# A sorting front end on one core: all units merged to 256 keys, the layers within 32 wires as 32x32 tiles

### What is the reference?

```python
x3 = x.reshape(B, M, F)                                   # 4, 4096, 256
corr = jnp.einsum('bmf,bnf->bmn', x3, x3) / F
s = -jnp.sort(-corr, axis=-1)
ranks = jnp.round(jnp.linspace(1.0, M - 1, NB_POOLS)).astype(jnp.int32)
pooled = jnp.take(s, ranks, axis=-1)
...
x = x + pooled
t = layernorm(x)
...
for ei in range(NUM_EXPERTS):
    g = jnp.where(topk_i == ei, w, 0.0).sum(-1)
    hh = jax.nn.gelu(t @ W1[ei] + b1[ei], approximate=False)
    out = out + g[..., None] * (hh @ W2[ei] + b2[ei])
```

### What does the change do?

All 8 units are merged to 256 keys by the front end, 8 x 36 = 288 ticks per pair, and VectorE's list of stages begins at runs of 256. The 13 ticks whose layers stay within 32 wires are 8 products of 32x32 instead of 4 of 64x64 each; they use 8 of the 16 tiles of TensorE's array, in two sets that alternate from tick to tick and from slot to slot. The slots run 2 ticks behind one another instead of 10, so that all three are in such ticks at about the same time, and the FFN pieces of TensorE stand at fixed spots in that stretch, one after every third tick of the list. Two buffers of one unit each (`extra`) take the first unit of the second and the second unit of the third pair of a body of three pairs, which VectorE's first stage reads in place of that part of `fresh`. ScalarE's queue issues the load of the next pair's rows right after the last corr. To make room, one slot's buffer is shared with constants used before the loop.

```diff
+QUARTER = 32
+WITHIN_32 = 13
+
...
+def small_tiles(first_set):
+
+    blocks, out = quarters(LAYERS[0]), []
+    for n in range(1, WITHIN_32 + 1):
+        which = (n + first_set) % 2 if n < WITHIN_32 else 0
+        new, nets, products = {}, [], []
+        for k in range(2):
+            for q in range(4):
+                rows = blocks[q, k]
+                items = in_rows(LAYERS[n], {w for m in rows for w in m[1:]})
+                nets.append(matrix(LAYERS[n - 1], rows, items, False))
+                to = q ^ (which + 2 * k)
+                new[to, k] = items
+                products.append((q * QUARTER, QUARTER, k, 0, QUARTER, to * QUARTER, k))
+        assert all((m == nets[0]).all() for m in nets)
+        blocks = new
+        out.append((np.concatenate([nets[0]] * 4), products))
+    return halves(blocks), out
...
-SORT_PLAN = ([(x, PLAIN_AT_64) for x in LAYERS[1:SORT32 + 5]] + [(LAYERS[SORT32 + 5], LATER_64)]
+SORT_PLAN = ([(x, PLAIN_AT_64) for x in LAYERS[WITHIN_32 + 1:SORT32 + 5]] + [(LAYERS[SORT32 + 5], LATER_64)]
              + [(x, LATER_64) for x in LAYERS[SORT32 + 6:SORT32 + 10]]
              + [(x, LATER_128) for x in LAYERS[SORT32 + 10:-1]])
-LAST_PLAN = [(LAYERS[-1], LATER_128)]
 MERGE_PLAN = ([(LAYERS[-1], CROSS_SIDES), (MEET, CROSS_SIDES)] + [(halving(256, k), CROSS_SIDES) for k in (64, 32)]
...
-SORTED, SORT_TICKS = plan_of(SORT_PLAN, ROWS_16, PLAIN_AT_64, LAYERS[0], False)
-LAST_ROWS, LAST_TICKS = plan_of(LAST_PLAN, SORTED, LATER_128, LAYERS[-2], True)
+SMALL_ROWS, SMALL_TICKS = small_tiles(0)
+OTHER_ROWS, OTHER_TICKS = small_tiles(1)
+assert SMALL_ROWS == OTHER_ROWS
+SORTED, SORT_TICKS = plan_of(SORT_PLAN, SMALL_ROWS, PLAIN_AT_64, LAYERS[WITHIN_32], False)
 MERGED_ROWS, MERGE_TICKS = plan_of(MERGE_PLAN, SORTED, LATER_128, LAYERS[-2], True)
...
-MERGED_UNITS = 6
-PLAIN_UNITS = UNITS - MERGED_UNITS
-LO = MERGED_UNITS * UNIT_KEYS
...
 CORR_AT = net_of(CORR_NET)
-SORT_PART = [("corr", CORR_AT, False)] + ticks_of_net(SORT_TICKS)
-PLAIN_TICKS = SORT_PART + (ticks_of_net(LAST_TICKS) + [("wires", (net_of(LAST_WIRES_NET), LAST_WIRES_NET.shape[1] // WIRES),
-                                                       False)] if PLAIN_UNITS else [])
-MERGED_TICKS = SORT_PART + ticks_of_net(MERGE_TICKS, 1) + [
+TICKS = [("corr", CORR_AT, False)]
+for (net_, here), (same, there) in zip(SMALL_TICKS, OTHER_TICKS):
+    assert (net_ == same).all()
+    first_ = net_of(net_)
+    TICKS.append(("tile", (placed(here, first_), placed(there, first_)), False))
+TICKS += ticks_of_net(SORT_TICKS) + ticks_of_net(MERGE_TICKS, 1) + [
     ("wires", (net_of(MERGED_WIRES_NET), MERGED_WIRES_NET.shape[1] // WIRES), False)]
...
-BEHIND = 10
+BEHIND = 2
...
-                    self.entries += [(r, u, t) for t in range(len(ticks))]
+                    self.entries += [(r, u, t) for t in range(len(TICKS))]
...
+assert len(TICKS) % 2 == 0 and BEHIND % 2 == 0
...
+H_BODY = SLOTS * BODY
+EXTRA = {(1, 0): 0, (2, 1): 1}
+
+
+def kept_in(r, u):
+
+    return ("extra", EXTRA[r, u]) if (r, u) in EXTRA else ("main", u)
+
+
+def pairs_since_used(r, u):
+
+    return next(n for n in range(1, BODY_PAIRS + 1)
+                if any(kept_in((r - n) % BODY_PAIRS, v) == kept_in(r, u) for v in range(UNITS)))
...
+DEV_AFTER, TURN_AFTER = 30, 90
+QUIET = range(3, 16)
+SPOTS = [SLOTS * (j * len(TICKS) + t) + SLOTS - 1 for j in range(BODY // len(TICKS)) for t in QUIET]
+PIECES = ["turn", "table"] + [(what, e, n) for e in range(EXPERTS) for what in ("up", "down") for n in range(HC)]
...
+def first_spots():
+
+    apart = [len(PIECES) + 1] * (BODY_PAIRS - 1)
+    assert sum(apart) + len(PIECES) <= len(SPOTS)
+    for first in range(2 * len(SPOTS)):
+        found_ = [first + sum(apart[:r]) for r in range(BODY_PAIRS)]
+        if all(spot(n) >= last_wires(r + 1) + TURN_AFTER for r, n in enumerate(found_)):
+            return found_
...
+    for r, first in enumerate(first_spots()):
+        put(on_act, last_wires(r + 1) + DEV_AFTER, r, "deviation")
+        times = {}
+        for n, what in enumerate(PIECES):
+            h = spot(first + n)
+            put(on_pe, h, r, what)
+            if what in ("turn", "table"):
+                put(on_act, h + 2, r, what)
+            elif what[0] == "up" and what[2] % 2:
+                for m in (what[2] - 1, what[2]):
+                    put(on_act, h + (m % 2 + 1 if what[2] == 1 else m % 2), r, ("hidden", what[1], m))
+            elif what[0] == "down" and what[2] == HC - 1:
+                put(on_act, h + 1, r, ("out", what[1]))
+                times[what[1]] = h + 1
+            if what == "table":
+                times["table"] = h + 2
...
-    out, p = [], WIRES
+    out, p = [], 2 * WIRES
...
+    z0 = sb("z0", [P, UNIT_GROUPS * 2 * P], F32)
+    in_bf = z0[:].bitcast(BF16)
...
+    extra = sb("extra", [P, 2, 2, UNIT_KEYS], F32)
...
-                    load_rows(i + 1)
...
                 elif how == "tile":
-                    for half, chunk, first, width, to, to_bank in at:
-                        rr = slice(half * HALF, (half + 1) * HALF)
+                    for row, height, chunk, first, width, to, to_bank in at[s % 2]:
+                        rr = slice(row, row + height)
                         last = nc.tensor.matmul(bank[to:to + width, to_bank, :], b.net[rr, first:first + width],
                                                 flat[rr, chunk * BANK:(chunk + 1) * BANK], start=True, stop=True)
...
+                    for r, back, what in ON_PE.get(h, ()):
+                        pair = (body - back) * BODY_PAIRS + r
                         if not isinstance(body, int) or 0 <= pair < PAIRS - 2:
-                            ffn_piece(pair, place)
+                            ffn_piece(pair, what)
...
+            def first_stage(r, target, g, p):
+
+                at = g * M
+                kept = [u for u in range(UNITS) if kept_in(r, u)[0] == "main"]
+                runs = [[kept[0]]]
+                for u in kept[1:]:
+                    if u == runs[-1][-1] + 1:
+                        runs[-1].append(u)
+                    else:
+                        runs.append([u])
+                for u in range(UNITS):
+                    if u not in kept:
+                        here = slice(at + u * UNIT_KEYS, at + (u + 1) * UNIT_KEYS)
+                        compare(b.extra[:, kept_in(r, u)[1], g, :], target[:, here], p, p)
+                for run in runs:
+                    here = slice(at + run[0] * UNIT_KEYS, at + (run[-1] + 1) * UNIT_KEYS)
+                    last = compare(fresh[:, here], target[:, here], p, p)
                 return last
...
                         if s == 0:
-                            last = compare(fresh[:, here], target[:, here], p, k)
-                        elif s == FIRST_MERGE:
-                            old, new = slice(here.start, min(edge, here.stop)), slice(max(edge, here.start), here.stop)
-                            if old.start < old.stop:
-                                last = compare(source[:, old], target[:, old], p, k)
-                            if new.start < new.stop:
-                                last = compare(fresh[:, new], target[:, new], p, k)
-                        elif (p, k) == (1024, 1024):
-                            last = bring_together(source, target, h)
+                            last = first_stage(in_body, target, h, p)
...
                 act.wait_ge(fe_ready[s], body * BODY + (n + 1))
+                if found(r, u, t) == LAST_CORR[r] and (not isinstance(pair, int) or pair + 1 < PAIRS):
+                    act.dma_start(rows[:], b.xnt_d[:, :, bass.ds((pair + 1) * (2 * P), 2 * P)]).then_inc(rows_in, 16)
...
-                if how == "corr" and u >= PLAIN_UNITS:
+                if how == "corr":
                     for m in range(2):
...
-                elif how == "corr":
-                    last = nc.scalar.activation(flat, bank, ACT.Abs, bias=b.cst[:, C_LIFT:C_LIFT + 1],
-                                                scale=1.0 / D)
                 elif how == "wires":
-                    if not (isinstance(body, int) and body == 0 and r == 0):
-                        read = 1 if u < PLAIN_UNITS else FIRST_MERGE + 1
-                        act.wait_ge(sorted_, ((pair - 1) * N_FULL + read) * 2)
-                    to, at = (fresh_high, u * UNIT_KEYS) if u < PLAIN_UNITS else (
-                        fresh_low, (u - PLAIN_UNITS) * UNIT_KEYS)
-                    last = nc.scalar.activation(to[:, :, at:at + UNIT_KEYS], bank, ACT.Copy, bias=-1.0)
+                    since = pairs_since_used(r, u)
+                    if not (isinstance(pair, int) and pair < since):
+                        act.wait_ge(sorted_, ((pair - since) * N_FULL + 1) * 2)
+                    where, at = kept_in(r, u)
+                    to = fresh_both[:, :, at * UNIT_KEYS:(at + 1) * UNIT_KEYS] if where == "main" else b.extra[:, at]
```

(174 more changed lines are left out.)

4 lines of the change are left out of this document (1 added, 3 removed).

### What did one profiled run look like?

The page is one execution under the profiler, slowest core; times in us unless marked ns, Lnnn a source line. Parts: engine busy times, 40 slices in busy tenths (PEclk is TensorE's granted clock), DMA queues, the critical chain, the costliest instruction groups (busy, mean ns, idle before and its releaser), DMA issues. The chain is left out here.

```text
span 27253.3 us, 491046 instructions
## 1 busy us (share of the span) xinstructions
PE 23361.7 (86%) x190703; PEld 10379.9 (38%) x190704; DVE 25006.6 (92%) x23993; ACT 19254.4 (71%) x25707; POOL 2495.3 (9%) x1536
## 2 busy tenths in 40 slices
PE   2679999999999999999999999999999999944483
PEld 2443333333333333333333333333333333323483
DVE  8875999999999999999999999999999999994435
ACT  1668777777777777777777777777777777736710
POOL 0004883000000000000000000000000000005600
PEclk6899999999999999999999999999999999976655
DMA  2000000000000000000000000000000000001104
GB/s 91 15 17 2 7 7 7 7 6 7 13 7 7 7 6 7 7 6 6 13 7 7 7 6 7 7 7 13 7 7 7 6 7 7 7 5 17 15 10 152
DMA packets 409727, 375.60 MB, mean 14 GB/s; under 512 B 185732, under 2 KB 367504, under 8 KB 405712
## 3 DMA queue, kind: packets, MB, share of 16 engines
q1 hardware_dynamic: 340498, 312.44, 3.6%
q0 software_dynamic: 49024, 10.52, 0.5%
q10 hardware_dynamic: 17984, 21.50, 0.2%
HBM read 188.60 MB, written 155.66 MB: 13 GB/s over the span
## 5 line engine op out<-in xcount | busy, mean ns | idle before, releaser
L1717 ACT ACTIVATE z<-psum 128x1024 f32<-128x1024 f32 x10684 | 10852.2, 1079 | 1359.7 <-PE psum L1453 1339.6
L1453 PE MATMUL psum<-z,net 64*64 64x512 f32 (+1 forms) x99136 | 11155.4, 602 | 155.5 <-ACT z L1717 116.8
L1616 DVE TENSOR_TENSOR arena<-arena 128x1024 f32<-128x1024 f32 (+17 forms) x5824 | 10361.4, 1779 | 429.9 <-ACT arena L1713 381.4
L1617 DVE TENSOR_TENSOR arena<-arena 128x1024 f32<-128x1024 f32 (+17 forms) x5824 | 10357.9, 1778 | 0.0
L1717 ACT ACTIVATE cst<-psum 128x1024 f32<-128x1024 f32 x5316 | 5754.0, 1082 | 649.0 <-PE psum L1453 641.7
L1453 PE MATMUL psum<-cst,net 64*64 64x512 f32 (+1 forms) x49344 | 5874.4, 602 | 99.1 <-ACT cst L1717 64.5
L1453 PEld LDWEIGHTS psum<-z,net 64*64 64x64 f32 (+1 forms) x99136 | 2817.4, 125 | 6637.0 <-issue 6501.9
L1447 PE MATMUL psum<-rows,arena 128*128 128x256 f32 x8192 | 2063.4, 409 | 1083.7 <-ACT arena L1713 1003.4
L1976 POOL DMA_INDIRECT arena<-table_d,arena x752 | 776.5, 1033 | 20757.1 <-DVE arena L1900 20543.8
L1453 PEld LDWEIGHTS psum<-cst,net 64*64 64x64 f32 (+1 forms) x49344 | 1403.1, 125 | 3320.1 <-issue 3253.7
L1447 PEld LDWEIGHTS psum<-rows,arena 128*128 128x128 f32 x8192 | 1633.4, 204 | 1705.8 <-issue 1029.8
(11 more groups left out here) (252 smaller groups left out, 13455.0 us busy)
## 6 DMA issues: line engine op xcount, KB each, us to landing
y_d<-ys SPq DMA_DIRECT2D x256, 256.0 KB
arena<-y_d SPq DMA_DIRECT2D x64, 1024.0 KB, 5.5
arena<-in_x SPq DMA_DIRECT2D x34, 512.0 KB, 5.1
x<-in_x SPq DMA_DIRECT2D x65, 256.0 KB
xnt_d<-arena SPq DMA_DIRECT2D x32, 512.0 KB, 3.1
hk_d<-arena SPq DMA_DIRECT2D x32, 512.0 KB, 4.3
arena<-hk_d SPq DMA_DIRECT2D x4, 4096.0 KB, 12.6
rows<-xnt_d SPq DMA_DIRECT2D x64, 256.0 KB
```

The source lines that it names most:

```text
L1453: last = nc.tensor.matmul(bank[to:to + width, to_bank, :], b.net[rr, first:first + width], flat[rr, chunk * BANK:(chunk + 1) * BANK], star ...
L1616: nc.vector.tensor_tensor(hi_out, hi_in, lo_in, ALU.max)
L1617: return nc.vector.tensor_tensor(lo_out, hi_in, lo_in, ALU.min)
L1717: last = nc.scalar.activation(flat, bank, ACT.Abs)
```

### What were the times without the change?

| what | value |
|---|---|
| time, median of three runs | 26,997.71 us |
| span of the profiled execution | 27,253.3 us |
| PE busy (TensorE matmul) | 23,361.7 us (86%) |
| DVE busy (VectorE) | 25,006.6 us (92%) |
| ACT busy (ScalarE) | 19,254.4 us (71%) |
| POOL busy (GpSimd) | 2,495.3 us (9%) |

### Did it help?

The edit saved 0.84% of the run time.

The changed kernel takes 26,771.32 us (median of four runs, 26,761.65 to 26,796.02), against 26,995.87 us for the kernel before in the same comparison: a ratio of 0.9916, 95% interval 0.9902 to 0.9930. It is faster, by 225 us instead of the 1,178 forecast, and outside the range.

The account below looks back on a forecast made before the run. VectorE set the pace before at 344.8 us per pair; afterwards the front end would, at 344.4 - 18 = 326.4. Over 64 pairs that is 1,178 us less, about 25,820 us, range 25,580 to 26,550.

Parts of the forecast that it names:

- the extra buffers let the uneven completion of pairs be absorbed: Between front end and VectorE's sort: the extra buffers absorb pairs completing unevenly; no size given.
- The small tiles: TensorE's 32x32 ticks: neighbours overlap, making room for FFN pieces; some 18 of ScalarE's 30.7 us tile-tick waits per pair go.
- the front end's undisturbed pace: Front end in mid loop: 344.4 - 18 = 326.4 us per pair, setting the new pace just above VectorE's.
- The strongest way to slower: TensorE's small tiles don't overlap, 1.10 us per tick against 1.01: 9.4 us more per pair, 27,570 us; slower 0.09.
- VectorE's saving: VectorE's sort: eight stages dropped over a quarter of the keys, four operations each, save 19.9 us per pair.
- The length of a pair: Mid loop of the kernel before: 29 ScalarE waits at the wires tick in 10,000 us give 344.8 us per pair.
- VectorE's floor: VectorE alone after the change: 344.8 x 0.996 - 19.9 = about 323.5 us per pair; holding the kernel at 25,640 us.

### Why was the prediction right in its direction and wrong in its size?

The time went down, but by 225 us where 1,178 were forecast: 26,771 us measured against 25,820 us predicted (range 25,580 to 26,550).

**The step that failed: "the extra buffers let the uneven completion of pairs be absorbed".** The prediction gave no number for it and looked only at where the keys are kept. There it was right: ScalarE's wait for VectorE at the wires ticks (which lay the keys into the buffers) fell from 512.5 to 1.8 us in 10,000 us of the loop; what the extra buffers alone are worth, no run shows. But the lead of the front end is limited by every place where its in-order engines wait for VectorE, and the change had moved another one. The square root of the layer norm, on ScalarE, needs VectorE's variance of the pair before, which VectorE writes only after it has begun the next sort. The change puts it 30 half ticks (steps of the schedule, one tick of one slot each), some 37 us, behind a pair's last wires tick. With the slots in step the pairs should end some 360, 261 and 360 us apart, and VectorE needs some 328 us for one, so that once in three pairs it begins 60 us late, and ScalarE, with every tick behind the square root, stands for 39 us. That lead is then missing, and VectorE waits for the next two pairs.

**This is the main cause, shown by runs.** With the square root put 72 half ticks behind the wires (and the reload of the residual rows later, so that its queue isn't held up) the kernel took 26,010 us, 761 us less; ScalarE's wait fell from 390.0 to 22.4 us in 10,000 and VectorE's from 370.0 to 5.7. With it at 15 half ticks the kernel took 27,121 us, 350 us more, slower than before the change; the wait grew by 18.7 us each time, with nothing else moved. So the placing of one 0.2 us instruction held back 761 of the 951 us by which the forecast was missed; the reload was never moved alone, but in the changed kernel's loop no engine waited for it. That the unevenness comes from the slots in step is read from the schedule and the timeline; no run spaced the slots differently. Before the change the pairs ended 362, 343 and 336 us apart, and the square root stood behind a wires tick that had already waited for VectorE.

**The small tiles: the overlap is there, its term was mis-sized.** The prediction counted on neighbouring ticks of 32x32 tiles overlapping, so that TensorE has room for the FFN pieces, and took 18 us of ScalarE's 30.7 us of waits for tile ticks off each pair. With all ticks on one set of eight tiles, the square root at 72 half ticks, the kernel took 26,765 us instead of 26,010, so the overlap is needed. The waits themselves, in the kernel before and, below, in that with the square root at 72:

```profile
ACT z L1717 <- PE psum L1453: 593.2, 608, 1.2
...
ACT cst L1717 <- PE psum L1453: 287.8, 291, 1.2
```

```profile
ACT z L1809 <- PE psum L1555: 525.7, 987, 3.2
...
ACT cst L1809 <- PE psum L1555: 11.1, 25, 0.7
```

At 346.6 and 330.0 us per pair (worked out below) that is 30.5 and 17.7 us per pair: 12.8 us went, not 18. ScalarE's waits at the corr ticks, which the prediction didn't count, fell too, from 684.5 to 600.1 us in 10,000, 3.9 us per pair. So it is in part luck that the front end's undisturbed pace (eight rounds of the schedule for three pairs, 984.3 us without ScalarE's stall) came out at 328.1 us per pair beside 326.4 forecast. The Trainium skill says in "TensorEngine Tiling (Array Packing)", Key Properties, that different tiles can run weight loads and matmuls in parallel. The traces agree: a group of three such ticks and one piece took 3.4 us with two sets and 3.8 with one.

**The strongest way to slower: its price was too high.** Without overlap 27,570 us were forecast, at 1.10 us of TensorE for each tick of small tiles. The kernel without overlap but with the square root at 72 took 26,765 us and was still faster than before; its small ticks kept TensorE busy for 1.02 us each (3,100.5 us in 10,000, 48,603 records, 16 to a tick).

**VectorE's saving: slightly mis-sized.** The eight stages dropped were taken at 19.9 us per pair by the durations of their operations. Durations overlap, and starts tell the pace. In the kernel before, VectorE's timeline has the first two operations of these stages, two copies that belong to them and that the prediction left out, and the first operation of what follows:

```profile
2380.31 0.69 DVE L1616 TENSOR_TENSOR arena<-arena 128x512 f32<-128x512 f32 x1 [381.41 <-ACT arena L1713]
2380.92 0.68 DVE L1617 TENSOR_TENSOR arena<-arena 128x512 f32<-128x512 f32 x1
...
2383.40 0.42 DVE L1637 COPY arena<-arena 128x512 f32<-128x512 f32 x1
...
2385.34 0.28 DVE L1637 COPY arena<-arena 128x256 f32<-128x256 f32 x1
...
2398.13 1.23 DVE L1616 TENSOR_TENSOR arena<-arena 128x1024 f32<-128x1024 f32 x1
```

With the copies they took 2,398.13 - 2,380.31 = 17.8 us. The length of a pair was off as well: 29 waits in 10,000 us gave 344.8 us, but the table loads of the square root, one per pair, gave in the kernel before and in that with the square root at 72:

```profile
L1722 ACT ACT_TABLE_LOAD  x59: 1283/1283/1283, 3089.9 to 23194.5; - x59
```

```profile
L1814 ACT ACT_TABLE_LOAD  x62: 1283/1283/1283, 3138.4 to 23266.9; - x62
```

(23,194.5 - 3,089.9) / 58 = 346.6 us, and (23,266.9 - 3,138.4) / 61 = 330.0 us. VectorE's floor is thus 0.995 x 330.0 = 328.3 us per pair rather than 323.5, and no lower than the front end's own 328.1: with the square root at 72 neither engine waits long for the other. The 190 us by which even this kernel lies above 25,820 are mostly a smaller saving per pair, 346.6 - 330.0 = 16.6 us where 344.8 - 326.4 = 18.4 were forecast. From its first min to its last (L1617 before, L1717 after) VectorE's sort took 24,544.3 - 2,380.9 = 22,163 us before and 23,556.5 - 2,397.8 = 21,159 us with the square root at 72: 1,005 us less, where 1,178 were forecast. That is 173 of the 190; the rest is open.

### What carries over to other kernels?

When two engines run ahead of one another through buffers, list every wait by which the leader depends on the follower, not only the buffers' own: here the earliest placed one set the lead, and the added buffers didn't lengthen it. On an engine that executes in order, place a small instruction that needs the slower engine's result by the largest lag and not the mean one, but no later than its own reader allows (with a slower front end VectorE waited 91.2 us in 10,000 for the square root at 72 half ticks). Two engines that both waited long for each other in one trace were the sign of it here, and a schedule that groups work (slots in step) needs a lead as long as its longest irregularity, 60 us in this case.

### What was not expected of the hardware?

Four row groups of a small-tile tick write to the same PSUM bank, each to its own 32 partitions, and don't slow one another visibly. Such a tick of eight products, four to a bank, kept TensorE busy for 1.02 us where all ticks use one set of tiles; a tick of four 64x64 products, two to a bank, kept it busy for 1.03 us in the kernel before (6,607.7 us in 10,000, 51,188 records, 8 to a tick). Twice the products per bank cost no more time. The Trainium skill says in "TensorEngine Tiling (Array Packing)", Gotcha 1: PSUM Pressure, that different row tiles cannot access the same PSUM bank simultaneously; these times show no turn-taking between row tiles that write to different partitions. A VectorE operation's listed duration (0.69 us at 512 elements) was longer than the 0.61 us from its start to the next one's, so that sums of durations overstate short operations: 19.8 us for the 32 max and min operations of the eight stages and 0.7 for their two copies, 20.5 in all, against 17.8 by starts, some 15%.
